# LayerNorm transposes in bf16 instead of f32, with a bf16 copy of each normalised tile and their own PSUM banks

## The diff under test

PSUM gets two bf16 tiles, `PTB1` and `PTB2`, which share the last two banks with `PQ3`; the transposes of stage A write to them instead of to `P[4]` and `P[5]`. GpSimd copies each normalised f32 tile to a bf16 tile, which lies in the still unused `attn_bf`, and TensorE transposes that one with the bf16 identity. The load of x tile i then waits for GpSimd's copy of tile i-2 and not for its transposes, and so does the load of the V weights for that of tile 15. The copy waits for the transposes of tile i-2. The two small matmuls of the setup write to `P[4]`.

```diff
-    PQ = [nc.alloc_psum_tensor(f"PQ{i}", [128, 1024], F32) for i in range(4)]
+    PQ = [nc.alloc_psum_tensor(f"PQ{i}", [128, 1024], F32) for i in range(3)]
+    PTB1 = nc.alloc_psum_tensor("PTB1", [128, 512], BF16)
+    PTB2 = nc.alloc_psum_tensor("PTB2", [128, 512], BF16)
+    nc.bump_psum(banks=-2)
+    PQ.append(nc.alloc_psum_tensor("PQ3", [128, 1024], F32))
...
+    xb_a = [attn_bf[:, 0:C], attn_bf[:, C:2 * C]]
...
+            if i == 0:
+                pl.wait("tensor", "v", v_consts)
...
-                    pb = P[4 + gi % 2]
+                    pb = PTB1 if gi % 2 == 0 else PTB2
...
-                                           x_sb[par][:, ic * 128:(ic + 1) * 128], ident_f32[:])
+                                           xb_a[par][:, ic * 128:(ic + 1) * 128], ident_bf[:])
...
-                    srcp = P[4 + gi % 2][:].rearrange("p (ic t) -> p ic t", t=128)
+                    srcp = (PTB1 if gi % 2 == 0 else PTB2)[:].rearrange("p (ic t) -> p ic t", t=128)
...
             if i >= 2:
-                pl.wait("sync", "t", ln_state[("tr_t", i - 2)])
+                pl.wait("sync", *norm_v[i - 2])
...
             pl.wait("gpsimd", "v", v_nmr)
+            if i >= 2:
+                pl.wait("gpsimd", "t", ln_state[("tr_t", i - 2)])
             def f_nm2(e, i=i, par=par):
                 e.drain()
                 e.tensor_scalar(x_sb[par][:], x_sb[par][:], rcol[par][:], negmr[par][:],
-                                ALU.mult, ALU.add).then_inc(SM["g"], 1)
+                                ALU.mult, ALU.add)
+                e.drain()
+                e.tensor_copy(xb_a[par][:], x_sb[par][:]).then_inc(SM["g"], 1)
...
         if jw == 1:
-            pl.wait("gpsimd", "t", ln_state["done_t"])
+            pl.wait("gpsimd", *ln_state["last_x_v"])
             pl.wait("gpsimd", "s", ln_state["last_x_s"])
```

More of the change, by code:

```diff
@@ L196, in f_t @@
         def f_t(e):
-            e.matmul(P[6][:, 0:1], lhsT=onesc[:], rhs=tau_sb[:], start=True, stop=True)
-            e.matmul(P[6][:, 1:2], lhsT=onesc[:], rhs=negat1[:], start=True, stop=True).then_inc(SM["t"], 1)
+            e.matmul(P[4][:, 0:1], lhsT=onesc[:], rhs=tau_sb[:], start=True, stop=True)
+            e.matmul(P[4][:, 1:2], lhsT=onesc[:], rhs=negat1[:], start=True, stop=True).then_inc(SM["t"], 1)
         pl.emit("tensor", f_t)
@@ L202, in f_v2 @@
         def f_v2(e):
-            e.tensor_copy(tau_col[:], P[6][:, 0:1])
-            e.tensor_copy(negtau_col[:], P[6][:, 1:2]).then_inc(SM["v"], 1)
+            e.tensor_copy(tau_col[:], P[4][:, 0:1])
+            e.tensor_copy(negtau_col[:], P[4][:, 1:2]).then_inc(SM["v"], 1)
         pl.emit("vector", f_v2)
```

## What the kernel has to compute

```python
xn = _layernorm(x, axis=-1)                       # x: (4, 2048, 2048) f32
# attention: 16 heads of 128, q/k/v L2-normalised, causal softmax, times nu
q, k, v = l2norm(xn @ wq.T), l2norm(xn @ wk.T), l2norm(xn @ wv.T)
p = softmax(where(causal, einsum('bhqd,bhkd->bhqk', q, k) * tau, -inf))
attn = einsum('bhqk,bhkd->bhqd', p, v) * nu
# MoE: 32 experts of 768, top 8 of the softmax of xn @ gate_w.T, renormalised
g = silu(einsum('th,ehi->eti', xn, w_gate)); u = einsum('th,ehi->eti', xn, w_up)
ffn = einsum('eth,te->th', einsum('eti,eih->eth', g * u, w_down), full_w)
out = x + attn + ffn
```

## Baseline

| quantity | value |
|---|---|
| time, median of 2 runs | 6288.97 us (6252.67 to 6325.26) |
| the profiled execution's own time | 5716.57 us |
| its span, slowest core (core 3) | 5714.8 us |
| TensorE busy over the span | 5143.7 us (90%) |
| VectorE / ScalarE / GpSimd busy | 1646.4 / 740.9 / 364.6 us |
| mean granted TensorE clock | 0.948 of full speed |
| 32 to 290 us (nearly all of stage A): TensorE busy | 139.1 of 258.0 us, granted clock 0.72 |
| 400 to 1000 us: TensorE busy | 489.2 of 600.0 us |
| 3000 to 5700 us (experts): TensorE busy | 2604.9 of 2700.0 us, granted clock 0.99 |

### Profiler output for the unedited kernel

The page is one execution under the profiler, slowest core; times in us unless marked ns, Lnnn a source line. Parts: engine busy times, 40 slices in busy tenths (PEclk is TensorE's granted clock), DMA queues, the critical chain, the costliest instruction groups (busy, mean ns, idle before and its releaser), DMA issues.

```text
span 5714.8 us, 59798 instructions; the slowest of 8 cores (5695.8 to 5714.8 us)
## 1 busy us (share of the span) xinstructions
PE 5143.7 (90%) x23180; PEld 2280.9 (40%) x23180; DVE 1646.4 (29%) x2557; ACT 740.9 (13%) x2033; POOL 364.6 (6%) x637
## 2 busy tenths in 40 slices
PE   4586969787599999999999999999999999999995
PEld 2232414242244444444444444444444444444443
DVE  2233434444322222222222222222222222222223
ACT  3333333333100000000000000000000000000000
POOL 1120101000000000000000000000000000000000
PEclk7787979898799999999999999999999999999997
DMA  3140211110144444334444443344445543444444
GB/s 83 54 59 1 31 15 21 25 16 1 23 74 73 82 85 77 67 67 70 76 76 75 84 86 67 67 67 74 74 74 84 88 72 67 67 72 76 74 79 135
DMA packets 89432, 365.20 MB, mean 64 GB/s; under 512 B 10948, under 2 KB 35780, under 8 KB 60484
## 3 DMA queue, kind: packets, MB, share of 16 engines
q0 software_dynamic: 84112, 327.39, 34.3%
q1 hardware_dynamic: 5044, 33.98, 1.7%
HBM read 680.17 MB, written 8.39 MB: 120 GB/s over the span
## 4 chain that ended last, share of the span: by engine, by line
PE 82%; DMA 6%; DVE 4%; ACT 3%; issue 3%; POOL 1%; ACTq 0%; POOLq 0%; DVEq 0%; SPq 0%
PE PQ L908 11%; PE PQ L907 11%; PE PQ L434 10%; PE PQ L844 10%; PE PQ L847 10%; PE PQ L846 10%; PE PQ L845 10%; DMA wd_sb<-wd 5%; PE PQ L559 2%; PE PQ L556 2%; PE PQ L580 2%; DMA x_sb<-x 1%; DVE acc L921 1%; PE PQ L229 1%; PE PQ L888 1%
## 5 line engine op out<-in xcount | busy, mean ns | idle before, releaser
L844 PE MATMUL PQ<-xn_own,guw_sb 128*128 128x512 bf16 x3072 | 1164.9, 379 | 39.6 <-DVE acc L921 30.5
L846 PE MATMUL PQ<-xn_own,guw_sb 128*128 128x512 bf16 x3072 | 1165.0, 379 | 0.0
L845 PE MATMUL PQ<-xn_own,guw_sb 128*128 128x512 bf16 x3072 | 1165.0, 379 | 0.0
L847 PE MATMUL PQ<-xn_own,guw_sb 128*128 128x512 bf16 x3072 | 1164.9, 379 | 0.0
L908 PE MATMUL PQ<-gu_sb,wd_sb 128*128 128x512 bf16 x2880 | 1091.5, 379 | 0.0
L907 PE MATMUL PQ<-gu_sb,wd_sb 128*128 128x512 bf16 x2880 | 1091.5, 379 | 0.0
L865 DVE TENSOR_TENSOR gact<-gact,PQ 128x1024 bf16<-128x1024 bf16 x192 | 234.5, 1222 | 2357.7 <-ACT gact L858 2357.7
L921 DVE TENSOR_TENSOR acc<-acc,PQ 128x1024 f32<-128x1024 f32 x480 | 586.2, 1221 | 656.3 <-PE PQ L908 656.3
L858 ACT ACTIVATE gact<-PQ 128x1024 bf16<-128x1024 f32 x192 | 196.6, 1024 | 3834.3 <-PE PQ L847 3834.3
L844 PEld LDWEIGHTS PQ<-xn_own,guw_sb 128*128 128x128 bf16 x3072 | 300.6, 98 | 414.0 <-issue 55.7
L847 PEld LDWEIGHTS PQ<-xn_own,guw_sb 128*128 128x128 bf16 x3072 | 300.7, 98 | 363.0 <-issue 0.8
(11 more groups left out here) (112 smaller groups left out, 2598.6 us busy)
## 6 DMA issues: line engine op xcount, KB each, us to landing
guw_sb<-guw POOLq DMA_DIRECT2D x192, 1024.0 KB, 10.1
wd_sb<-wd POOLq DMA_DIRECT2D x192, 512.0 KB, 17.8
x_sb<-x SPq DMA_DIRECT2D x24, 1024.0 KB, 4.9
wt_sb<-wkt POOLq DMA_DIRECT2D x64, 128.0 KB, 8.5
wt_sb<-wvt POOLq DMA_DIRECT2D x64, 128.0 KB, 8.1
wt_sb<-wqt POOLq DMA_DIRECT2D x64, 128.0 KB, 8.2
out<-out_sb SPq DMA_DIRECT2D x8, 1024.0 KB, 4.7
wr_sb<-wT_sb POOLq DMA_DIRECT2D x32, 2.0 KB, 9.4
```

The source lines that it names most:

```text
L844: e.matmul(gp0[:], lhsT=lg, rhs=rx0, start=st_, stop=sp_)
L845: e.matmul(gp1[:], lhsT=lg, rhs=rx1, start=st_, stop=sp_)
L846: e.matmul(up0[:], lhsT=lu, rhs=rx0, start=st_, stop=sp_)
L847: last = e.matmul(up1[:], lhsT=lu, rhs=rx1, start=st_, stop=sp_)
```

## Forecast, written ahead of the run

In the first 310 us a ring of dependences, with no engine full, was taken to set 17.0 us a tile. Ring 20 + V weights 8.6 - copy 2, about 27 us off 6289, gave 6262 us, range 6190 to 6310.

## Timing with the edit

The edit hardly moved the run time (-0.34%).

The change made the kernel slightly faster: the ratio of the time after to the time before is 0.9966, with a 95% interval of 0.9949 to 0.9983, about 19 us of 5718. By the raw medians it is 6044.96 us (17 runs) against 6100.14 us (16 runs). In more than half of the executions of either kernel one die or both ran at a lower clock, which moves the medians by hundreds of microseconds and says nothing of the change; the ratio and the comparisons that follow leave those out, and the other executions took 5717.7 to 5719.9 us before (with one of 5740.7) and 5696.4 to 5701.5 us after (with one of 5717.0).

What follows compares the result with a forecast made beforehand.

Steps and rivals of the forecast that it cites:

- the ring: First 310 us: a ring of dependences, no engine full, sets 17.0 us a tile; shortening it saves 18 to 22 us.
- The level: Whole kernel: 6262 us predicted, range 6190 to 6310 us, with 0.92 chance of staying within 2%.
- The transposes and the evacuation: In each tile's ring: bf16 saves 1.1 us on eight transposes, up to 0.3 us more on VectorE's evacuation.
- the transposes' own PSUM banks: Third rival, named with the experiments, about the transposes having their own PSUM banks; no size or chance given.
- The early V weights: Before the V projection: weights load some 13 us earlier, so TensorE's 8.6 us wait goes away whole.
- The copy on GpSimd: Each tile's bf16 copy, about 2 us, fits GpSimd's idle time; on the path only in the first tile, for 2 us.
- The strongest way to slower: GpSimd's copy slows VectorE or enters the ring: 16 times 4 us, 6353 us; slower by over 2% given 0.04.
- The earlier x loads: First 310 us: x loads may start earlier but don't end the waits of the ring; no gain counted.

## Afterwards

### Why the mechanism held and the predicted level did not

**The main cause.** The change gains about 20 us in the first 310 us of the kernel and nothing behind them. Two thirds come from a shorter ring of waits in the LayerNorm stage, whose cycle fell from 16.89 to 15.92 us a tile (the ring goes from the K projection through head norms on ScalarE, the statistics of the next tile, VectorE's first evacuation, the last eight transposes and ScalarE's evacuation back to the projection); one third from V weights that no longer wait for the last transposes. With the early weight load alone taken back the kernel took 5706.5 us, against 5719.4 before; the cycle stayed at 15.92 us and the V projection began at 295.1 us. With the early load kept it begins at 287.1, and the kernel takes 5696 to 5702 us. The start of the V projection moved by 307.1 - 287.1 = 20.0 us, and the ratio of 0.9966 is 19.4 us of 5718. From the V projection to the end of the kernel it was 5399 us before and 5398 with the early weight load taken back (medians of the cores).

**The direction and the size were right.** The forecast was 27 us out of 6289, 0.43%; the measured gain is 0.34%, with 0.17% to 0.51% as its interval. That the time stays within 2% was given a chance of 0.92. Term by term, 20 us for the ring, 8.6 for the V weights and -2 for the copy became 13.6, 7.1 and -0.6, which sum to the 20 us by which the V projection moved.

**The level was wrong.** The forecast of 6262 us, with a range of 6190 to 6310, was built on 6289 us, the median of two runs. Over 16 runs the same kernel had a median of 6100.14 us, and the changed one 6044.96, below the range. The failed step is the base, 6289 us, from which the gain was taken off, and not a term of the sum: the times of the unchanged kernel lie anywhere from 5717.7 to 6594.1 us, and the profiled execution's 5716.57 us, beside two timed runs above 6250, already showed that spread. A range 120 us wide around a median of two was too narrow for it. The two medians are 55 us apart, nearly three times what the change gains; the rest is chance in how many long executions each has, and had they fallen otherwise the same forecast could have come out inside its range.

**The transposes and the evacuation: right in kind, too large in size.** Forecast were 1.1 us a tile from eight transposes and up to 0.3 from VectorE's evacuation, 18 to 22 us over 16 tiles. The eight transposes went from 1.94 to 1.01 us and the evacuation from 0.69 to 0.42, together 1.20 us a cycle. The cycle gave back only 0.97, 13.6 us over the 14 cycles from tile 1 to tile 15. The term left out is the projection itself, which the forecast kept at its old length. In the means of tiles 2 to 14 the stretch from VectorE's evacuation to the projection fell from 3.84 to 2.66 us, the projection rose from 5.65 to 5.85, and the rest of the cycle stayed at 7.4 us within 0.02. So the projection explains the shortfall, and neither the transposes' own PSUM banks nor anything else in the ring leaves a difference to explain.

That the projection grew by its clock is shown: its length times the granted clock of its own stretch is 3.6 us in every tile of both kernels, and the mean clock of these stretches fell from 0.63 to 0.62. With TensorE kept busy by matmuls that nothing reads, the granted clock from 60 to 260 us was 0.84, a projection took 3.61 us in more than half of the tiles in place of 4.9 to 6.56, and the kernel 5674.99 us. Why the clock was a little lower after the change is argued and not shown: from 60 to 260 us it was 0.69 before and 0.68 after (core 2), while TensorE was busy for 105.6 and for 96.1 us of the 200, since shorter work on TensorE within a ring that others set leaves it idle for a larger share.

The Trainium skill says of VectorE (page "VectorE: DVE Perf Modes", section "Why PSUM operands drop a tier") that an operand in PSUM caps an instruction at the mode 2x_1P, which is that of 16-bit tensors, and f32 at 1x. The trace agrees in kind: 0.42 us for 512 elements read as bf16 against 0.69 us for 512 read as f32, the fixed part of an instruction included.

**The early V weights: right.** The wait of 8.6 us was forecast to go whole, and it went: the V projection has no idle time in front of it. From the start of the last K projection to the start of the first V projection it was 17.7 us before and 10.7 after, 7.1 us less and not 8.6. Two things make the difference: 8.60 us was the wait of core 3, the longest, where the median of the cores was 7.8, and the last K projection took 5.98 us where it had taken 5.09, at the clock again.

**The copy on GpSimd: right, at its place.** It was put at 2 us, off the ring, and 2 us once in tile 0. With the copy alone added to the kernel before, the cycle stayed at 16.89 us, the first projection came 3.1 us later (2 us of it by the copy, the rest by a later start of GpSimd), and the kernel took 5724.91 us for 5719.38. In the full change tile 0 loses only 0.6 us, since its own 16 transposes and their evacuations are shorter. The strongest way to slower, a copy that enters the ring or stretches VectorE's work by 4 us a tile to 6353 us in all, did not happen: VectorE's f32 evacuation took 0.69 us with the copy and without it.

**The earlier x loads: right that they bring nothing.** With them late the cycle was 15.90 us, with them early 15.92.

### What to carry to other kernels

In a ring of waits through several engines, only the links on the ring count: here eight of the sixteen transposes of a tile and the first of VectorE's two evacuations, while 1.9 us more a tile on an engine that sat idle for 12 us cost nothing but its first tile. Here 0.2 us of the 1.2 saved a tile went back through a lower clock in TensorE's other link; look at the granted clock of the stage before counting a link that did not change at its old duration. A forecast of a level can be no tighter than the scatter of the base's own runs; a relative one can.

### What the runs showed that was not expected

- Before the change a projection took nearly the same time in each tile, 5.5 to 5.9 us on core 3 (5.09 in the last). After it, on the same core, it swings from tile to tile between 4.90 and 6.56 us, with the same 16 matmuls. The granted clock of its stretch was 0.61 to 0.65 in each of tiles 1 to 14 before, and goes from 0.54 to 0.73 after: the fall of the clock came at nearly the same place of each cycle before, and no longer does.
- 15 added matmuls a tile whose result is thrown away made the changed kernel another 24 us faster: 5674.99 us, where it took 5696 to 5702 and the kernel before 5719.38. The cycle fell from 15.92 to 14.45 us in the mean, and was 13.54 where both projections at its ends ran at a granted clock of 1.00; the granted clock from 60 to 260 us was 0.84 for 0.68, a mixture of its two levels of 1.2 and 2.4 GHz. The Trainium skill (page "TensorE: Matmul & The Clock Gate", section "Part 1: The HAM clock gate") puts it that the default state is throttled and activity releases the throttle; the trace agrees, by the two figures just given.
- ScalarE's evacuation of 128x512 from PSUM took 0.60 us whether it read f32 or bf16; VectorE's fell from 0.69 to 0.42 us.
